# Moving work between VectorE, GpSimd and ScalarE in a two-layer attention kernel: low halves of z, paired powers, late residuals

### What does this kernel compute?

```python
# twice, for 16 sequences of 256 tokens and 256 features (8 heads, then 16)
xn = layernorm(x, w, b)
q = softmax(heads(xn @ Wq + bq), axis=features); k = softmax(heads(xn @ Wk + bk + mask), axis=tokens)
v = (xn @ Wv + bv) * mask
y = q @ (k.T @ v)                                  # per head
h = layernorm(y, w2, b2) * (1 + scale) + shift     # scale, shift from the condition, per sequence
x = x + silu(h) @ W_out + b_out
```

### What was edited?

- In layer two (items from 16) the low half of z is made on GpSimd by a subtraction. The constant that was added in this operation and on ScalarE is now added to `x_shift` ahead of the normalisation, by a small operation on VectorE (`x_offset_plus`), and the high half is a plain copy.
- For most items the power of x of item j and that of y of item j - 5 are one operation on four columns (`both_powers`).
- The residuals of items 25 to 29 are split: ScalarE copies the bank out of PSUM with the scale, GpSimd adds the copy to x at the end. Two additions of the shift (items 28 and 29) go from VectorE to GpSimd.
- The order of the stages in a step is new on all engines, with one order for layer one (`step_one`) and one for layer two (`step`), and the written-out last steps are in a new order. Shown are GpSimd's and VectorE's; on TensorE the products of q and v of a step of layer two now stand together, and `attend` behind them; on SyncE the stores and turns of a step changed places.

```diff
-    SCALE_ON_DVE, SHIFT_ON_DVE = LAST - 2, LAST - 4
+    SCALE_ON_DVE, SHIFT_ON_DVE = LAST - 2, LAST - 2
     ASIDE = (LAST - 3, LAST - 1)
+    COPIED = range(LAST - 7, LAST - 2)
+    COPIES = 3
     X_VAR_ON_DVE = 4
     EARLY = 4
+    Z_LOW_ON_POOL = B
+    BOTH_POWERS = range(4, LAST - 6)
+    BETWEEN = 5
...
-        x_stats, x_mv, x_rstd = pair("x_stats", [P, T * 6]), pair("x_mv", [P, T * 2]), pair("x_rstd", [P, T])
-        x_ve, y_ve = pair("x_ve", [P, T]), pair("y_ve", [P, T])
+        x_stats, x_mv, rstd = pair("x_stats", [P, T * 6]), pair("x_mv", [P, T * 2]), pair("rstd", [P, 2 * T])
+        ve = pair("ve", [P, 2 * T])
+        x_ve, x_rstd = [t[:, 0:T] for t in ve], [t[:, 0:T] for t in rstd]
+        y_ve, y_rstd = [t[:, T:2 * T] for t in reversed(ve)], [t[:, T:2 * T] for t in reversed(rstd)]
...
+        def out_read(j):
+            if j in COPIED:
+                return (o_copied, j - COPIED.start + 1)
+            return (x_new, j + 1 if j < COPIED.start else j + 1 - len(COPIED))
+
+        def summed(j):
+            return (x_late, j - COPIED.start + 1) if j in COPIED else out_read(j)
+
+        def out_copy(a):
+            return part(w_raw[0], (a.index - COPIED.start) % COPIES, N)
...
+        def y_rooted(j):
+            if j in BOTH_POWERS:
+                return (x_rstd_ready, j + BETWEEN + 1)
+            return (y_rstd_ready, j + 1 if j < BOTH_POWERS.start else j + 1 - len(BOTH_POWERS))
...
-                nc.scalar.activation(z_hi[p][:, :], z[p][:, :], ACT.Identity, bias=z_plus[:, 0:1]).then_inc(z_hi_ready, 1)
+                if j < Z_LOW_ON_POOL:
+                    nc.scalar.activation(z_hi[p][:, :], z[p][:, :], ACT.Identity, bias=z_plus[:, 0:1]).then_inc(z_hi_ready, 1)
+                else:
+                    nc.scalar.activation(z_hi[p][:, :], z[p][:, :], ACT.Copy).then_inc(z_hi_ready, 1)
...
+            def copy_out(a):
+
+                j = a.index
+                act.wait_ge(o_done, j + 1)
+                if j - COPIES in COPIED:
+                    act.wait_ge(*summed(j - COPIES))
+                nc.scalar.activation(out_copy(a), out_bank(a), ACT.Copy, scale=1.0 / OUT_SCALE).then_inc(o_copied, 1)
...
+            def both_powers(a):
+
+                j, y = a.index, a.index - BETWEEN
+                p = a.parity
+                pool.wait_ge(*varied(j))
+                pool.wait_ge(z_ready, j - 1)
+                pool.wait_ge(y_ve_ready, y + 1)
+                pool.wait_ge(y_z_ready, y - 1)
+                pool.tensor_tensor(rstd[p][:, :], ve[p][:, :], neg_half[:, :], ALU.pow).then_inc(x_rstd_ready, 1)
+
+            def z_low(a):
+
+                if a.index >= Z_LOW_ON_POOL:
+                    j, p = a.index, a.parity
+                    pool.wait_ge(z_hi_ready, j - EARLY + 1)
+                    pool.wait_ge(zt_lo_in[p], z_landed(j - 2))
+                    pool.tensor_tensor(z_lo[p][:, :], z[p][:, :], z_hi[p][:, :], ALU.subtract).then_inc(z_lo_late, 1)
...
+            def add_copied_out(a):
+
+                j = a.index
+                pool.wait_ge(o_copied, j - COPIED.start + 1)
+                pool.wait_ge(x_plus_ready, j + 1)
+                pool.tensor_tensor(sequence_of(a), sequence_of(a), out_copy(a), ALU.add).then_inc(x_late, 1)
...
+            def step_one(s):
+
+                if s == 16:
+                    k_weights_low(1)
+                both_powers(item(s, 1))
+                do(k_scaled_heads, item(s, 4))
+                do(film_shift, item(s, 7))
+                do(normalise_y, item(s, 6))
+                do(add_out_bias, item(s, 1))
+                do(x_variance, item(s, 0))
+                do(film_scale, item(s, 6))
+
             def step(s):
 
+                both_powers(item(s, 1))
                 do(k_scaled_heads, item(s, 4))
-                do(x_power, item(s, 1))
-                do(y_power, item(s, 6))
+                do(normalise_y, item(s, 6))
                 if s == 18:
                     qv_weights_low(1)
-                if s == 16:
-                    k_weights_low(1)
-                do(normalise_y, item(s, 6))
                 do(film_shift, item(s, 7))
+                do(film_scale, item(s, 6))
+                do(z_low, item(s, 1))
+                do(x_variance, item(s, 0))
                 do(add_out_bias, item(s, 1))
-                do(film_scale, item(s, 6))
-                do(x_variance, item(s, 0))
...
+            def x_offset_plus(a):
+
+                if a.index >= Z_LOW_ON_POOL:
+                    p = a.parity
+                    dve.wait_ge(x_offset_ready, a.index - Z_LOW_ON_POOL + 1)
+                    vec.tensor_scalar(x_shift[p][:, :], x_shift[p][:, :], Z_SCALE, None, ALU.add).then_inc(x_shift_ready, 1)
...
+            def step_one(s):
+
+                if s == 16:
+                    film_columns(1)
                 do(att_scale, item(s, 5))
                 do(y_variance, item(s, 6))
-                if s == 8:
-                    k_weights(1)
-                if s == 22:
-                    out_weights_low(1)
-                if s == 16:
-                    film_columns(1)
                 do(gate, item(s, 8))
                 do(q_maximum, item(s, 4))
                 do(x_offset, item(s, 1))
-                if s == 8:
-                    qv_bias_row(1)
                 do(residual, item(s, 10))
+                do(q_shift, item(s, 4))
+                do(x_statistics, item(s, 0))
+                do(g_low, item(s, 8))
+                do(y_sums, item(s, 5))
+                do(k_shift, item(s, 3))
+                do(y_divide, item(s, 5))
+                do(x_aggregate, item(s, 0))
+                do(y_statistics, item(s, 5))
+                do(z_low, item(s, 1))
+                do(y_aggregate, item(s, 5))
+                do(k_sums, item(s, 3))
+
+            def step(s):
+
+                do(y_variance, item(s, 6))
+                do(att_scale, item(s, 5))
+                do(gate, item(s, 8))
+                do(q_maximum, item(s, 4))
+                do(residual, item(s, 10))
+                do(x_offset, item(s, 1))
+                if s == 22:
+                    out_weights_low(1)
+                do(x_offset_plus, item(s, 1))
                 do(q_shift, item(s, 4))
                 do(g_low, item(s, 8))
                 do(k_shift, item(s, 3))
@@ -1546,38 +1690,30 @@
                 do(y_divide, item(s, 5))
                 do(x_aggregate, item(s, 0))
                 do(y_statistics, item(s, 5))
-                if s == 9:
-                    qv_weights(1)
                 do(k_sums, item(s, 3))
                 do(y_aggregate, item(s, 5))
-                do(z_low, item(s, 1))
 
             def last_steps():
 
-                film_shift(at(28))
+                gate(at(27))
                 y_variance(at(29))
-                gate(at(27))
                 q_maximum(at(31))
                 att_scale(at(30))
                 q_shift(at(31))
                 g_low(at(27))
-                residual(at(25))
                 att_scale(at(31))
                 gate(at(28))
                 y_sums(at(30))
-                film_shift(at(29))
                 y_divide(at(30))
+                y_statistics(at(30))
                 g_low(at(28))
-                y_statistics(at(30))
-                residual(at(26))
+                y_aggregate(at(30))
                 y_sums(at(31))
-                y_aggregate(at(30))
+                y_variance(at(30))
                 y_divide(at(31))
-                y_variance(at(30))
+                gate(at(29))
                 y_statistics(at(31))
-                gate(at(29))
                 y_aggregate(at(31))
-                residual(at(27))
                 y_variance(at(31))
                 g_low(at(29))
                 film_scale(at(30))
@@ -1585,16 +1721,16 @@
                 film_scale(at(31))
                 gate(at(30))
                 film_shift(at(31))
-                residual(at(28))
                 gate(at(31))
                 turned_g_low(at(30))
-                residual(at(29))
                 turned_g_low(at(31))
                 residual(at(30))
                 residual(at(31))
```

More of the change, by code:

```diff
@@ L405, in first_steps @@
                 turn_z_high(at(9))
-            def step(s):
+            def step_one(s):
+                do(mask_row, item(s, 7))
+                do(turn_g_high, item(s, 13))
                 do(film_rows_of, item(s, 10))
[L410 to L414, removed]
                 do(turn_g_low, item(s, 13))
@@ L417, in step @@
                 do(turn_z_low, item(s, 6))
+            def step(s):
+                do(mask_row, item(s, 7))
+                do(store, item(s, 18))
+                do(film_rows_of, item(s, 10))
+                do(turn_g_high, item(s, 13))
+                do(turn_z_high, item(s, 6))
+                do(turn_g_low, item(s, 13))
+                do(turn_z_low, item(s, 6))
+                if s == 24:
+                    store_film_rows(1)
```

(106 more changed lines are left out.)

45 lines of the change are left out of this document (26 added, 19 removed).

### Where does the old version spend its time?

One profiled execution on the slowest core, in us unless ns is written; L12 is line 12 of the kernel. 1 busy time (PEld: TensorE's weight loads), 2 busy tenths in 40 slices (PEclk: granted clock), 3 DMA queues, 4 the chain that ended last, 5 costly groups with the idle time before them and its releaser, 6 DMA issues.

```text
span 282.6 us, 8947 instructions
## 1 busy us (share of the span) xinstructions
PE 263.6 (93%) x2772; PEld 189.7 (67%) x2772; DVE 264.9 (94%) x872; ACT 217.9 (77%) x497; POOL 217.1 (77%) x294
## 2 busy tenths in 40 slices
PE   3889999999999999999999999999999999999665
PEld 2346767666777577777777767777777777776543
DVE  3679999999999998999999999999999999999983
ACT  1557987886787789887799989999999999797320
POOL 1056589999999999999999888888988886694230
PEclk9999999999999999999999999999999999999979
DMA  6995358974956887566559764595575699977863
GB/s 221 372 336 145 80 129 163 187 124 100 183 115 130 133 132 111 95 132 78 132 124 127 146 119 115 109 154 115 133 119 122 138 164 156 157 166 173 177 187 113
DMA packets 84929, 41.77 MB, mean 148 GB/s; under 512 B 65617, under 2 KB 79121, under 8 KB 84882
## 3 DMA queue, kind: packets, MB, share of 16 engines
q1 hardware_dynamic: 77794, 33.07, 62.1%
q10 hardware_dynamic: 7088, 8.13, 9.4%
HBM read 21.68 MB, written 4.29 MB: 92 GB/s over the span
## 4 chain that ended last, share of the span: by engine, by line
POOL 32%; PE 32%; issue 17%; DVE 8%; DMA 7%; ACT 2%; POOLq 1%; ACTq 0%; DVEq 0%; SPq 0%
PE ps_qv L1777 11%; POOL y_z L892 7%; POOL h_half L240 6%; POOL x_all L923 5%; PE ps_k L1758 5%; POOL h L245 4%; POOL y_rstd L867 4%; PE ps_eo L1812 4%; PE ps_y L1904 4%; POOL x_rstd L858 3%; PE ps_eq L1857 2%; DMA m_row<-mask_rows 2%; DMA x_all<-in_x 2%; DMA mask_rows<-m_add 2%; PE ps_eo L1795 2%
## 5 line engine op out<-in xcount | busy, mean ns | idle before, releaser
L1777 PE MATMUL ps_qv<-w_hi,zt_hi 128*128 128x512 f16 x128 | 48.8, 381 | 0.6 <-DVE q_sub L1273 0.5
L1777 PE MATMUL ps_qv<-w_hi,zt_lo 128*128 128x512 f16 x128 | 48.5, 379 | 0.0
L1777 PE MATMUL ps_qv<-w_lo,zt_hi 128*128 128x512 f16 x128 | 48.5, 379 | 0.0
L923 POOL TENSOR_TENSOR x_all<-x_all,row_b 128x512 f32<-128x512 f32 x32 | 41.2, 1289 | 0.3 <-ACT z L522 0.2
L867 POOL TENSOR_TENSOR y_rstd<-y_ve,neg_half 128x2 f32<-128x2 f32 x32 | 22.5, 703 | 24.0 <-DVE y_ve L1357 24.0
L892 POOL TENSOR_SCALAR y_z<-y_n,y_neg,y_rstd 128x256 f32<-128x256 f32 x64 | 37.3, 591 | 2.9
L240 POOL TENSOR_TENSOR h_half<-y_z,film_ab 128x512 f32<-128x512 f32 x30 | 38.3, 1278 | 0.2
L858 POOL TENSOR_TENSOR x_rstd<-x_ve,neg_half 128x2 f32<-128x2 f32 x32 | 24.1, 753 | 17.7 <-DVE x_ve L235 15.8
L245 POOL TENSOR_TENSOR h<-h_half,film_ab 128x512 f32<-128x512 f32 x28 | 35.8, 1277 | 0.2
L1758 PE MATMUL ps_k<-zt_hi,w_hi 128*128 128x256 f16 x128 | 34.9, 273 | 0.7 <-DMA zt_hi<-z_hi 0.5
L563 ACT ACTIVATE ek<-k_neg,k_neg_max 128x256 f32<-128x256 f32 x64 | 31.9, 501 | 4.5 <-DVE k_neg_max L1228 4.1
(11 more groups left out here) (118 smaller groups left out, 696.9 us busy)
## 6 DMA issues: line engine op xcount, KB each, us to landing
film_ab<-film_rows SPq DMA_DIRECT2D x32, 256.0 KB, 3.5
m_row<-mask_rows SPq DMA_DIRECT2D x32, 128.0 KB, 3.7
out<-x_all SPq DMA_DIRECT2D x16, 256.0 KB, 3.1
x_all<-in_x ACTq DMA_DIRECT2D x6, 512.0 KB, 5.7
wemb<-in_w_emb ACTq DMA_DIRECT2D x8, 256.0 KB, 5.0
x_all<-in_x ACTq DMA_DIRECT2D x4, 256.0 KB, 5.2
w_raw<-in_w_in ACTq DMA_DIRECT2D x1, 768.0 KB, 5.6
w_raw<-in_w_in SPq DMA_DIRECT2D x1, 512.0 KB, 6.6
```

Source lines behind the costliest of these rows:

```text
L923: pool.tensor_tensor(by_token(sequence_of(a)), by_token(sequence_of(a)), row_b[a.layer][:, bo:bo + D].unsqueeze(1).to_broadcast([P, T, D]) ...
L1777: last = mm(part(ps_qv, t, BANK), zz[p][:, (t * C + c) * P:(t * C + c + 1) * P], w[l][:, c * W + D:(c + 1) * W], start=(n == 0), stop=(n = ...
```

### What were the times without the change?

| | |
|---|---|
| median of 3 runs (range) | 284.36 us (283.23 to 284.56) |
| the profiled execution: its time, its span | 284.62 us, 282.6 us |
| busy over the span: PE, DVE, ACT, POOL | 263.6, 264.9, 217.9, 217.1 us |
| 60 to 100 us and 100 to 140 us: PE busy | 38.86, 39.10 of 40 us |
| 60 to 100 us and 100 to 140 us: POOL busy | 38.44, 38.41 of 40 us |
| 145.3 to 251.2 us: PE, DVE, ACT, POOL busy | 105.79, 105.76, 96.05, 88.21 of 105.9 us |
| 265 to 283 us: PE, DVE, ACT, POOL busy | 9.82, 11.88, 2.92, 4.19 of 18 us |
| granted TensorE clock, mean | 0.994 |

### What was expected?

The prediction saw different limits in three stages: TensorE's 7.48 us a step in layer two, a busy GpSimd in layer one, y's last products in the tail. 0.6 + 0.8 + 2.1 = 3.5 us off 284.4 gave 280.9 us, range 278.4 to 284.8.

### What happened to the run time?

New time over old: 1.0263, so slower.

The changed kernel took 291.42 us (median of 4 runs, 290.35 to 292.12) against 284.46 us for the kernel before (4 runs): the ratio is 1.0263, with a 95% interval of 1.0229 to 1.0298. The span of the profiled execution grew from 282.6 to 289.2 us, 6.6 us. The mean granted TensorE clock is 0.994 in both.

The account below looks back on a forecast made before the run.

Parts of the forecast that it names:

- A power less in each step from item 9 on should give back 0.8 us: Layer one: GpSimd is busy for 96% of 60 to 140 us, so one power less a step gains 0.8 us.
- TensorE's 7.48 us a step bounds layer two, worth 0.6 us: Middle of layer two: VectorE's relief meets TensorE's 7.48 us; 14 steps gain at most 1.2 us, counted as 0.6.
- GpSimd can take the subtraction: Layer two: GpSimd's step of 6.7 us, less a power (0.69), plus a subtraction (1.16), makes 7.15, under 7.48 us.
- the rival of the prediction that gave 286.5 us: Layer two: four-column power takes 1.4 us, GpSimd's step 7.85, 14 steps lose 0.3 each; slower by over 0.5%: chance 0.11.
- 2.1 us from the tail: Last steps: VectorE loses 3.0 us of work ahead of item 31's variance; bounded by y's last products, gain 2.1 us.
- The copies and GpSimd's additions fit into idle time: Tail: the copies and additions that replace VectorE's residuals and shifts were taken to fit into idle time.

### Why was the prediction wrong?

The prediction forecast 280.9 us, from 0.6 us gained in the middle of layer two, 0.8 us in layer one and 2.1 us in the tail. The kernel took 291.42 us.

**The main cause.** In the changed kernel seven low halves of z in layer one (items 9 to 15; 128x512, two operands in SBUF) run on VectorE beside GpSimd's scaling `h_half`, and they end only after it: each took 1.63 or 1.64 us instead of 0.66 to 1.07, and ended 0.54 to 0.56 us after the scaling. From item 7 to item 13 the kernel lost 3.63 us. With this operation alone moved to where GpSimd does the powers, that stretch took 47.65 us instead of 51.56 (47.93 in the kernel before), the kernel took 287.67 us, and the ratio to the kernel before fell from 1.0263 to 1.0131: half of the loss. Between 60 and 140 us VectorE was busy for 97.8% of the time in the kernel before and for 98.4% in the changed one, so it had next to no idle time to take the longer operations from.

The Trainium skill states it in GPSIMD Engine Reference, sections Specifications and Key points: GpSimd shares its interfaces to SBUF with VectorE, and instructions of VectorE in a 2-port performance mode or with two SBUF inputs contend for them. The traces agree for the low half (two SBUF inputs, 0.66 us apart and 1.64 us beside). The Trainium skill's VectorE: DVE Perf Modes, section Mode 2×_2P, has a float32 operation of one tensor and a constant in SBUF use both read ports. The multiplication of two columns by -1, 0.17 us apart and 1.84 us beside, agrees.

**"A power less in each step from item 9 on should give back 0.8 us" in layer one: this step failed.** It looked at GpSimd's busy share and took VectorE's operations at fixed lengths, while the new order moved the low half from behind y's statistics, beside GpSimd's small operations, to a place ahead of them, beside the scaling. GpSimd did become freer (67.52 us busy between 60 and 140 us instead of 76.85), and it didn't help: from item 0 to item 17 the kernel lost 5.33 us instead of gaining 0.8. The trace of the kernel before could have warned, as one low half beside the scaling already took 1.58 us there, where most of the others took 0.66. The pairing was no gain either: with the two powers of layer one apart again two steps that had taken 8.30 us took 8.13, since VectorE had stood waiting for the longer paired power. That run took 288.43 us, but only 1.23 us of the difference lie between items 0 and 17, and 0.90 us are an earlier start of item 0, ahead of anything that was edited.

**The change of layers, items 13 to 17, had no term of its own and cost 1.90 us.** The move of the low half did not win this back (33.55 us, against 33.17 in the changed kernel and 31.27 before). Making y's sign by a reduction besides, an operation that had waited up to 1.84 us for GpSimd's scaling and its new low half, left 33.24 us. That run took 285.74 us (ratio 1.0057), but 1.82 of the 2.33 us that it won up to item 17 lie between items 5 and 8, behind waits of the same operation that the kernel before has too, so they explain nothing of the loss. What holds the change of layers up is open. The trace of that run has VectorE idle for 2.03 us there, until the paired power of GpSimd is done, which has made low halves of weights and of z ahead of it without a wait.

**TensorE's 7.48 us a step bounds layer two, worth 0.6 us: the limit was right, the size about half.** The steps fell from 7.57 to 7.51 us, and the 12 from item 17 to item 29 gained 0.28 us; the last two lost 1.54.

**GpSimd can take the subtraction: right in the middle of layer two, with one term too small.** A power of four columns takes 1.02 us, not what one of two does (0.69), and not twice that, which was the rival of the prediction that gave 286.5 us. With 1.02 the prediction's own sum for GpSimd's step is 7.48 us instead of 7.15, no longer under TensorE's. The sign of the result was the rival's, and the mechanism was not.

**2.1 us from the tail: failed.** Items 29 to 31 took 1.54 us more and the end behind them 0.06 us less. The waits that were read did shrink: TensorE no longer waits for a residual, and GpSimd's wait for the y variance of item 30 fell from 6.18 to 3.20 us. Other waits took their place. GpSimd's last low half of z waited 2.71 us for ScalarE and stands ahead of the shift of item 25, from which item 25's g is made; then TensorE waited 1.32 us for a low half of g to land. Putting SyncE's old order of turns back did not remove TensorE's wait, so GpSimd's is the likelier cause, and is argued, not shown. Later TensorE waited 2.54 us for another such landing, whose cause is open. Last, GpSimd's late additions made VectorE's last scaling and shift 1.74 and 1.15 us long; with the additions held back both took 0.69 and 0.68 us, but the span behind item 31 fell by no more than 0.40 us, and that run took 288.18 us against 287.67 without the hold. "The copies and GpSimd's additions fit into idle time" counted only GpSimd's idle time, not VectorE's operations beside it.

What stays open: what costs the 1.90 us at the change of layers, and what in the last steps of layer two costs the 1.54 us.

### What carries over to other kernels?

Before an operation is moved, read on the timeline what GpSimd runs at the place where it will stand: a low half on VectorE took the rest of GpSimd's scaling there and 0.55 us more. Such waits showed here as longer operations and not as idle time, so compare the shortest and the longest duration of one line, in the kernel before already (0.66 and 1.58 us for the low half). And where a tiny operation waits, look for a form that doesn't: a reduction over one element did the work of a multiplication by -1, and the run with it took 1.9 us less. Then look where the time was won: most of it lay in steps where the kernel before waits as well, so a better time did not show a cause.

### What did the runs show of the hardware that was not expected?

- A waiting operation of VectorE does not always get in between two operations of GpSimd: `y_neg` on two columns began beside the scaling, took 1.84 us and ended 0.02 us after the low half that GpSimd made next. Low halves that did get in between ended 0.55 us after the first of the two.
- It goes the other way too. When VectorE's low half is first, GpSimd's paired power beside it takes 1.25 instead of 1.02 us, and its scaling 1.72 instead of 1.27 us.
- A reduction of VectorE, and an operation with an operand in PSUM, did not get longer beside GpSimd: the reduction `y_neg` took 0.15 us inside a scaling of GpSimd, and `y_n`, which reads PSUM, took 0.67 to 0.69 us in all its 24 rows between 60 and 250 us of the changed kernel, 9 of which lie wholly inside a 128x512 operation of GpSimd.
- GpSimd's power takes 0.69 us for two columns and 1.02 us for four.
